# Expert up projection with the weights on the stationary side and a per-tile weight copy

**Trace summary.** How to read it: one execution, slowest core, us unless ns; L and a number is a source line. 1 busy time by engine, 2 the same in 40 slices (tenths; PEclk the granted TensorE clock), 3 DMA queues, 4 the chain that set the end, 5 groups by cost and what they waited for, 6 DMA issues and landing times.

```text
span 284.8 us, 5474 instructions
## 1 busy us (share of the span) xinstructions
PE 232.5 (82%) x1146; PEld 157.0 (55%) x1147; DVE 187.3 (66%) x578; ACT 126.3 (44%) x321; POOL 118.7 (42%) x185
## 2 busy tenths in 40 slices
PE   7697999876966965846999999999999999999200
PEld 4331435563763644713557777777777777776100
DVE  1653677889798896464585777677766767767053
ACT  2243566663463654405212455555455544555100
POOL 4090204346647548425500144444444444444430
PEclk9777799978679777596899999999999999999755
DMA  6899700001100001992312011121111111110093
GB/s 187 230 404 357 205 3 0 1 10 31 39 9 28 28 9 37 382 363 107 94 56 50 20 50 47 47 55 47 43 44 54 50 47 50 42 50 11 0 326 117
DMA packets 20208, 26.56 MB, mean 93 GB/s; under 512 B 4367, under 2 KB 14612, under 8 KB 19938
## 3 DMA queue, kind: packets, MB, share of 16 engines
q1 hardware_dynamic: 17794, 22.16, 24.3%
q0 software_dynamic: 2400, 4.24, 4.6%
HBM read 20.24 MB, written 6.86 MB: 95 GB/s over the span
## 4 chain that ended last, share of the span: by engine, by line
PE 66%; DVE 12%; DMA 7%; issue 6%; ACT 4%; POOL 2%; SPq 1%; POOLq 0%; DVEq 0%; ACTq 0%
PE bank L1132 11%; PE bank L1134 10%; PE bank L1141 10%; PE bank L979 7%; PE bank L1151 5%; PE bank L955 3%; PE bank L985 3%; PE bank L1108 3%; DMA slots<-payload,slot_i 2%; PE bank L937 2%; PE bank L1007 2%; DMA wv_sb<-in_L_xattn_W_v 2%; DVE topf L723 2%; PE bank L902 2%; PE bank L1015 2%
## 5 line engine op out<-in xcount | busy, mean ns | idle before, releaser
L428 POOL DMA_INDIRECT chosen<-yt,meta x43 | 42.2, 981 | 65.0 <-DMA chosen<-yt,meta 42.7
L410 POOL DMA_INDIRECT slots<-payload,slot_i x32 | 31.5, 983 | 29.6 <-ACT payload L565 20.8
L593 ACT ACTIVATE hidT<-bank 128x384 f32<-128x384 f32 x43 | 21.1, 491 | 50.3 <-PE bank L1151 50.3
L1141 PEld LDWEIGHTS bank<-we_sb,hidT 128*128 128x128 f32 x258 | 35.4, 191 | 12.7 <-issue 1.8
L883 DVE TENSOR_TENSOR work<-work 128x384 f32<-128x384 f32 x43 | 24.0, 558 | 22.2 <-ACT work L596 22.1
L1141 PE MATMUL bank<-we_sb,hidT 128*128 x258 | 35.9, 275 | 1.3 <-ACT hidT L593 1.3
L1132 PE MATMUL bank<-we_sb,tokT 128*128 x86 | 36.3, 504 | 0.0
L1134 PE MATMUL bank<-we_sb,tokT 128*128 x86 | 34.8, 486 | 0.0
L868 DVE TENSOR_TENSOR work<-bank,room 128x384 f32<-128x384 f32 x43 | 24.0, 558 | 8.7 <-issue 7.5
L388 POOL TENSOR_TENSOR pr<-ex,srec 128x512 f32<-128x512 f32 x16 | 16.6, 1044 | 29.2 <-DVE srec L686 29.0
L979 PE MATMUL bank<-room,prT 128*128 (+1 forms) x128 | 25.8, 368 | 2.2 <-ACT prT L513 1.9
(11 more groups left out here) (170 smaller groups left out, 410.3 us busy)
## 6 DMA issues: line engine op xcount, KB each, us to landing
we_sb<-in_L_ffn_We SPq DMA_DIRECT2D x1, 4608.0 KB, 16.2
room<-in_L_ffn_be SPq DMA_DIRECT2D x1, 3072.0 KB, 10.8
tok<-slots SPq DMA_DIRECT2D x43, 65.0 KB, 1.8
room<-chosen SPq DMA_DIRECT2D x8, 256.0 KB, 4.5
room<-in_L_ffn_be SPq DMA_DIRECT2D x1, 1536.0 KB, 9.1
room<-in_x SPq DMA_DIRECT2D x1, 1024.0 KB, 7.7
out_dram<-room SPq DMA_DIRECT2D x8, 128.0 KB, 2.1
slots<-pad_row SPq DMA_DIRECT2D x13, 65.0 KB, 1.9
```

The costliest lines, as they stand in the source:

```text
L410: g.indirect_dma_start(out=slots[:, :], out_offset=bass.IndirectOffsetOnAxis(ap=slot_i[:, par, j, k:k + 1], axis=0), in_=payload[:, par, j ...
L428: g.indirect_dma_start(out=chosen[:, :], out_offset=bass.IndirectOffsetOnAxis(ap=meta[:, v, 1:2].bitcast(U32), axis=0), in_=yt[:, v, :], i ...
L1141: ins = t.matmul(bank[4][:, 0:D], hidT[:, par, c * P:(c + 1) * P], w[:, c, :], start=(c == 0), stop=(c == RC - 1))
```

**Old kernel.**

- time, median of 3 runs (lowest to highest): 282.92 us (282.9 to 286.57)
- the profiled execution's own time: 286.51 us
- its span in the trace: 284.8 us
- TensorE matmul busy: 232.5 us (82%)
- TensorE weight load busy: 157.0 us (55%)
- VectorE busy: 187.3 us (66%)
- ScalarE busy: 126.3 us (44%)
- GpSimd busy: 118.7 us (42%)
- TensorE's share of the chain that ended last: 66%

**Computes.**

```python
D, E, HS, HR = 128, 12, 256, 384
def _geglu(h):
    a, g = jnp.split(h, 2, axis=-1)
    return a * jax.nn.gelu(g, approximate=False)
ys = _geglu(xf @ Ws1 + bs1) @ Ws2 + bs2                  # shared expert
logits = (xf @ Wr + br) / TAU
top_val, top_idx = jax.lax.top_k(logits, 2)
top_w = jax.nn.softmax(top_val, axis=-1)
...
h = jnp.einsum('nd,edh->enh', xf, We1) + be1[:, None, :]  # We1: 12 x 128 x 768
act = _geglu(h)
yE = jnp.einsum('enh,ehd->end', act, We2) + be2[:, None, :]
yr = jnp.einsum('end,ne->nd', yE, w)
return (ys + yr).reshape(B, T, Dm)
```

**Modification.** The weights of the up projection become the stationary side, in six blocks of 128 columns, and the tokens the moving side, so that the hidden row comes out already transposed. Its biases are then one per partition: they are transposed once, at the end of attention, and stored behind each expert's weights. VectorE copies each tile's 768 weight columns and 6 bias columns into one of two fixed buffers. The GELU takes its bias in the activation, three blocks a tile; bias and product of the other half are one VectorE instruction for each block. The hidden transposes, their copy, the two bias additions and the broadcast of the first biases to 128 partitions are gone. On TensorE the order within a turn becomes: up projection of this tile, down projection of the tile one back, turn the tokens of the next tile.

```diff
-        hidT = sb("hidT", [P, 2, HR])
+        HB = HE + 2 * RC
+        we1_sb = sb("we1_sb", [P, E, HB])
+        w_now = sb("w_now", [P, 2, HB])
...
 ACT, tile(i, u):
                 if on(i, -1, TILES):
                     keep_tokT(i + 1, 1 - par)
-                if on(i, 1, TILES):
-                    act.wait_ge(S["hidT_pe"], i)
-                    since(act, i, 3, S["y_pe"], i - 2)
-                    a.activation(hidT[:, 1 - par, :], bank[6][:, 0:HR], ACT.Copy).then_inc(S["hidT_done"], 1)
                 if on(i, 0, TILES):
-                    act.wait_ge(S["gb_done"], i + 1)
-                    a.activation(gel[:, par, 0:HR], gel[:, par, 0:HR], ACT.Gelu).then_inc(S["gelu_done"], 1)
+                    act.wait_ge(S["g_pe"], i + 1)
+                    act.wait_ge(S["w_done"], i + 1)
+                    since(act, i, 2, S["hid_done"], RC * (i - 1))
+                    for c in range(RC):
+                        a.activation(gel[:, par, c * P:(c + 1) * P], bank[par][:, c * P:(c + 1) * P], ACT.Gelu,
+                                     bias=w_now[:, par, HE + RC + c:HE + RC + c + 1]).then_inc(S["gelu_done"], 1)
...
 DVE:
+            def copy_weights(k, par):
+                since(dve, k, 2, S["a_pe"], k - 1)
+                since(dve, k, 2, S["hid_done"], RC * (k - 1))
+                v.tensor_copy(w_now[:, par, :], pick(we1_sb, expert_of(k))).then_inc(S["w_done"], 1)
 
             def tile(i, u):
                 par = u % 2
-                if on(i, 0, TILES):
-                    b1 = pick(b1_all, expert_of(i))
-                    dve.wait_ge(S["g_pe"], i + 1)
-                    v.tensor_tensor(gel[:, par, 0:HR], bank[par][:, 0:HR], b1[:, HR:HE], ALU.add
-                                    ).then_inc(S["gb_done"], 1)
-                    dve.wait_ge(S["a_pe"], i + 1)
-                    since(dve, i, 2, S["hidT_pe"], i - 1)
-                    v.tensor_tensor(hid[:, par, :], bank[2 + par][:, 0:HR], b1[:, 0:HR], ALU.add
-                                    ).then_inc(S["ab_done"], 1)
+                if on(i, 1, TILES):
+                    dve.wait_ge(S["a_pe"], i)
+                    since(dve, i, 3, S["y_pe"], i - 2)
+                    for c in range(RC):
+                        dve.wait_ge(S["gelu_done"], RC * (i - 1) + (c + 1))
+                        v.scalar_tensor_tensor(out=hid[:, 1 - par, c * P:(c + 1) * P], in0=bank[3 - par][:, c * P:(c + 1) * P],
+                                               scalar=w_now[:, 1 - par, HE + c:HE + c + 1], in1=gel[:, 1 - par, c * P:(c + 1) * P],
+                                               op0=ALU.add, op1=ALU.mult).then_inc(S["hid_done"], 1)
                 if on(i, 2, TILES):
...
                     v.tensor_tensor(yt[:, w, :], bank[4][:, 0:D], b2, ALU.add).then_inc(S["yb_done"], 1)
-                if on(i, 0, TILES):
-                    dve.wait_ge(S["gelu_done"], i + 1)
-                    dve.wait_ge(S["ab_done"], i + 1)
-                    v.tensor_tensor(hid[:, par, :], hid[:, par, :], gel[:, par, 0:HR], ALU.mult
-                                    ).then_inc(S["hid_done"], 1)
+                if on(i, -1, TILES):
+                    copy_weights(i + 1, 1 - par)
+
+            copy_weights(0, 0)
             tile_steps(dve, tile)
...
 PE, tile(i, u):
                 if on(i, 0, TILES):
-                    e_up = expert_of(i)
-                if on(i, -1, TILES):
-                    turn_tokens(i + 1, (u + 1) % 4)
-                if on(i, 0, TILES):
-                    w1 = pick(we1_sb, e_up)
+                    pe.wait_ge(S["w_done"], i + 1)
                     pe.wait_ge(S["tokT_done"], i + 1)
-                    t.matmul(bank[par][:, 0:HR], tokT[:, par, :], w1[:, HR:HE], start=True, stop=True
-                             ).then_inc(S["g_pe"], 1)
-                    t.matmul(bank[2 + par][:, 0:HR], tokT[:, par, :], w1[:, 0:HR], start=True, stop=True
-                             ).then_inc(S["a_pe"], 1)
-                if on(i, 2, TILES):
-                    w = pick(we2_sb, expert_of(i - 2))
-                    pe.wait_ge(S["hidT_done"], i - 1)
-                    since(pe, i, 3, S["yb_done"], i - 2)
-                    for c in range(RC):
-                        ins = t.matmul(bank[4][:, 0:D], hidT[:, par, c * P:(c + 1) * P], w[:, c, :], start=(c == 0),
-                                       stop=(c == RC - 1))
-                    ins.then_inc(S["y_pe"], 1)
+                    for out, lo, signal in ((bank[par], HR, "g_pe"), (bank[2 + par], 0, "a_pe")):
+                        for c in range(RC):
+                            ins = t.matmul(out[:, c * P:(c + 1) * P], w_now[:, par, lo + c * P:lo + (c + 1) * P],
+                                           tokT[:, par, :], start=True, stop=True)
+                        ins.then_inc(S[signal], 1)
                 if on(i, 1, TILES):
-
-                    pe.wait_ge(S["hid_done"], i)
-
+                    w = pick(we2_sb, expert_of(i - 1))
+                    since(pe, i, 2, S["yb_done"], i - 1)
                     if isinstance(i, int) and i == 1:
                         pe.wait_ge(S["yS_done"], 4)
                     for c in range(RC):
-                        ins = t.transpose(bank[6][:, c * P:(c + 1) * P], hid[:, 1 - par, c * P:(c + 1) * P],
-                                          ident[:, :])
-                    ins.then_inc(S["hidT_pe"], 1)
+                        pe.wait_ge(S["hid_done"], RC * (i - 1) + (c + 1))
+                        ins = t.matmul(bank[4][:, 0:D], hid[:, 1 - par, c * P:(c + 1) * P], w[:, c, :], start=(c == 0),
+                                       stop=(c == RC - 1))
+                    ins.then_inc(S["y_pe"], 1)
+                if on(i, -1, TILES):
+                    turn_tokens(i + 1, (u + 1) % 4)
```

More of the change, by code:

```diff
@@ L73, in flamingo_block @@
         room = sb("room", [P, sum(sizes)])
-        b1_all = room[:, 0:E * HE].rearrange("p (e n) -> p e n", e=E)
-        b2_all = room[:, E * HE:E * (HE + D)].rearrange("p (e n) -> p e n", e=E)
+        b2_all = room[:, 0:E * D].rearrange("p (e n) -> p e n", e=E)
         x_sb = room[:, 0:sizes[0]].rearrange("p (b j d) -> p b j d", b=B + 2, j=J)
@@ L94, in flamingo_block @@
         ws2_sb = sb("ws2_sb", [P, SC, D])
-        we1_sb = sb("we1_sb", [P, E, HE])
+        HB = HE + 2 * RC
+        we1_sb = sb("we1_sb", [P, E, HB])
+        w_now = sb("w_now", [P, 2, HB])
+        b1_raw = sb("b1_raw", [E, HE])
         we2_sb = sb("we2_sb", [P, E, RC, D])
@@ L209, in flamingo_block @@
         up_pe gel_done hidS_done yS_pe yS_done
-        tokT_pe tokT_done meta_done g_pe a_pe gb_done ab_done gelu_done hid_done hidT_pe hidT_done y_pe yb_done yt_done
+        b1T_pe b1T_done w_done tokT_pe tokT_done meta_done g_pe a_pe gelu_done hid_done y_pe yb_done yt_done
         fin_a fin_pool stored""".split()
@@ L285, in _ @@
             sp.dma_start(ws2_sb[:, :, :], Ws2.rearrange("(c p) n -> p c n", p=P)).then_inc(S["ld_ws"], 16)
-            sp.dma_start(we1_sb[:, :, :], We1.rearrange("e d n -> d e n")).then_inc(S["ld_we"], 16)
+            sp.dma_start(b1_raw[:, :], be1).then_inc(S["ld_b1"], 16)
+            sp.dma_start(we1_sb[:, :, 0:HE], We1.rearrange("e d n -> d e n")).then_inc(S["ld_we"], 16)
             sp.dma_start(we2_sb[:, :, :, :], We2.rearrange("e (c p) n -> p e c n", p=P)).then_inc(S["ld_we"], 16)
@@ L290, in _ @@
             sp.dma_start(slots[E * CAP:E * CAP + P, :], pad_row[:, :]).then_inc(S["pads_stored"], 16)
[L291 to L294, removed]
             sp.wait_ge(S["scores_pe"], NT)
@@ L297, in _ @@
             sp.wait_ge(S["xb_done"], B)
[L298 to L302, removed]
+            sp.dma_start(room[:, 0:E * D], be2.rearrange("e n -> (e n)").partition_broadcast(P)).then_inc(S["ld_b2"], 16)
             sp.wait_ge(S["pad_ready"], 1)
@@ L523, in step @@
             def step(s, par):
+                if isinstance(s, int) and s == B:
+                    act.wait_ge(S["b1T_pe"], 1)
+                    a.activation(we1_sb[:, :, HE:HB].rearrange("p e c -> p c e"),
+                                 bank[4][:, 0:2 * RC * E].rearrange("p (c e) -> p c e", e=E), ACT.Copy
+                                 ).then_inc(S["b1T_done"], 1)
                 if on(s, 2):
@@ L859, in _ @@
             dve.wait_ge(S["table_done"], 2)
-            dve.wait_ge(S["ld_b1"], 16)
-            dve.wait_ge(S["ld_b2"], 32)
+            dve.wait_ge(S["b1T_done"], 1)
+            dve.wait_ge(S["ld_we"], 16)
+            dve.wait_ge(S["ld_b2"], 16)
+            def copy_weights(k, par):
+                since(dve, k, 2, S["a_pe"], k - 1)
+                since(dve, k, 2, S["hid_done"], RC * (k - 1))
+                v.tensor_copy(w_now[:, par, :], pick(we1_sb, expert_of(k))).then_inc(S["w_done"], 1)
             def tile(i, u):
                 par = u % 2
-                if on(i, 0, TILES):
-                    b1 = pick(b1_all, expert_of(i))
-                    dve.wait_ge(S["g_pe"], i + 1)
```

(15 more changed lines are left out.)

**Estimate beforehand.** The prediction took TensorE to bound the expert stage: removing 0.33 us of transposes but lengthening 0.11 to about 0.75 makes a turn 2.74 us, 0.31 more, or 13 us over 43 tiles, giving 296 us, range 288 to 307.

**After the run.** New time over old: 1.0998, so slower.

The changed kernel takes 315.9 us (median of four runs, 312.51 to 319.15), and the kernel before 284.75 us in the same comparison (four runs, 282.9 to 286.63). The ratio is 1.0998, with a 95% interval of 1.0822 to 1.1175, so the change made it about 10% slower.

A forecast was written before the change was run, and what follows sets the result against it.

The forecast's parts named there:

- the round trip from TensorE to ScalarE's copy and back: TensorE's order: transpose 0.27, ScalarE's copy 0.27 and two hand-overs at 0.11, about 0.75 us in place of 0.11.
- the same in blocks of 128 columns: Up projection on TensorE: as many columns stream at the down projection's rate per column, so its 1.32 us stays.
- The turn that the prediction built from these parts: TensorE's turn after the change: 0.75 + 1.32 + 0.67 = 2.74 us, 0.31 us more than before.
- the turn before: One TensorE turn of the old kernel, taken by starts as 2.43 us, with 0.33 for the hidden transposes.
- The first weight copy: Start of the expert stage: VectorE's first copy of weights delays it by some 2 us.
- the shorter end: End of the expert stage: a shorter drain gives back the some 2 us lost at the start.
- just in time: VectorE's row: products, bias sum and weight copy end about 2.6 us after the next token copy, soon enough.
- a slip: VectorE's row ending later than needed, which would add 0.1 or 0.2 us a turn.
- The weight copy: VectorE's new copy of 774 columns, twice the 384 that take 0.56 us, so about 1 us.
- The fear that TensorE's clock would fall with the gaps: TensorE: with gaps of 0.6 us in each turn the clock may not stay full, stretching the range upward.
- the strongest way to be wrong: Round trip overlaps the down projection, TensorE full at 2.1 us a turn, 269 us; faster by over 2%: 0.07.

**Why the prediction was wrong.**

**The main cause.** The change was about 10% slower (315.9 us against 284.75 us in the same comparison) because it moved one transpose, the token turn of the next tile, from the head of TensorE's turn to its end, right ahead of the matmuls that need its result. With that transpose put back and everything else of the change kept, the kernel took 265.58 us, 6.5% less than before (ratio 0.9354, interval 0.9077 to 0.9631). With that move alone made in the old kernel, it took 313.54 us in one run. The expert stage itself, where the clock was full in every trace, took 109.7 us before and 140.9 after, 91.3 with the transpose put back, and 135.5 in the old kernel with the transpose late.

**What was right.** The prediction said slower, by the round trip from TensorE to ScalarE's copy and back that now stands in TensorE's order, and put 0.75 us on it. It measured 0.73 to 0.81 us. The up projection was said to cost the same in blocks of 128 columns: with TensorE full it took 1.34 us, against 1.32. The turn that the prediction built from these parts, 2.74 us, is nearly what the kernel shows when only the round trip is left in it: 2.84 us with the GELUs ahead of the token copy. That this kernel's total, 296.18 us in one run, equals the forecast of 296 is luck: the turn before was taken 0.10 us too short as well (2.43 us from one turn, where the mean is 2.53), and the two errors cancel in the difference. The first weight copy and the shorter end were also as said: TensorE waited 1.7 us for that copy, and from the last up projection to the last down projection it took 3.15 us in place of 5.34.

**What was wrong.** The prediction was 296 us, with 307 at the top of its range; the kernel took 315.9 us. The step that failed is the one on VectorE: that products, bias sum and weight copy end "just in time", with 0.1 or 0.2 us a turn for a slip. It compared only the end of that row, the weight copy, with the up projection that needs it. The link that came too late stands in its middle. The bias sum reads the one PSUM bank that the next down projection overwrites, so the down projection waits for it. The chain is as follows. The GELU of a tile stands behind the copy of the next tile's tokens in ScalarE's order, so it starts 2.98 us after its own up projection (218.31 to 221.29); with the two swapped it is 1.02 us (200.18 to 201.20). The three products follow the GELUs, the bias sum follows the products, and it ends at 223.13 us, 0.18 us after the up projection of that turn could have given way (221.54 and 1.41); the hand-over to TensorE takes another 0.25. The down projection then starts 1.82 us after the up projection on average (1.84 in this turn) where 1.41 are enough, and its own six matmuls take 0.77 us where they take 0.67 without a wait ahead. Together that is 0.51 us a turn. Cutting the chain at either end takes it away: a turn fell from 3.35 us to 2.84 with the GELUs first, and to 2.83 with the bias sum ahead of the products.

About half of the 0.51 us is a gap inside that row, which the prediction did not have either. In the hardware loop the bias sum starts 0.18 to 0.30 us after the products, behind the load of the expert's number. In the turns ahead of the loop it starts at once, and a turn with the same order takes 3.08 us there, 0.27 less. This is a comparison within one trace; no run took the gap away alone.

The Trainium skill, page "PSUM — Partial Sum Buffer", section "Engine vs sequencer instructions", says that the queues of ScalarE and VectorE are strict FIFO and that matmuls start in program order. The trace agrees: a GELU that could start 1.02 us after its up projection started after 2.98, only behind the token copy, and one swap in ScalarE's order was worth 0.51 us.

**The sum, as measured.** One turn, the work for one tile, took 2.53 us before. A full TensorE needs 2.12 with the rest of the change: 0.41 less. The three hidden transposes are 0.33 of it, and the longer turn at the loop's branch, which is gone, 0.10; the up projection gives back 0.02. The round trip adds 0.71 (2.83 less 2.12) and the late down projection 0.51, which gives 3.34; the trace has 3.35. The turns ahead of the loop are shorter (15.14 us for the five from 152.71 to 167.85), and so is the end behind the last up projection, by 2.2 us, so the stage grew by 31.2 us and not by 43 times 0.82, which is 35.

**Sizes that did not matter.** The weight copy was put at about 1 us and took 0.565; TensorE does not wait for it in the steady loop. The Trainium skill, page "VectorE: DVE Perf Modes", section "Mode 2×_2P — use both read ports for one tensor", says that a copy within SBUF can move two float32 elements per cycle where an operation on two tensors moves one. The trace agrees: 774 columns copied in 565 ns, and 384 columns of a product of two tensors in SBUF, in the kernel before, in 558 ns. The fear that TensorE's clock would fall with the gaps was not borne out: the granted clock stayed at 1.00, the 2.4 GHz level, with TensorE busy for 15.70 of 20 us.

**The way to the other side.** The prediction named a full TensorE at 2.1 us a turn and 269 us as the strongest way to be wrong. The reason that it gave, a round trip that overlaps with the down projection, did not come about. But 2.12 us a turn, and 265.58 us in all, is what the rest of the change is worth with the transpose in its old place.

**What to carry to other kernels.**

When a diff changes an engine's program order, walk the loop once for every wait in it, and not only for the last link of each row: a buffer that is freed in the middle of a row can be what holds the next turn. A small producer whose result makes a round trip through another engine belongs a full stage ahead of its consumer, with independent work between; here 0.11 us of TensorE work in the wrong place cost 1.2 us a turn. When a change bundles a new layout with a new order, measure them apart: without the late transpose the change gained 6.5%, and the late transpose alone, in one run, lost 9 to 11% against the runs of the old kernel.

**What the runs showed of the hardware that was not expected.**

The load of the expert's number into a register of VectorE takes 0.30 us, twice a tile, and inside the hardware loop it can stand open. In the turns ahead of the loop of the changed kernel the bias sum (L883) follows the products (L875) at once, as in the timeline of one of them:

```profile
158.84 0.87 DVE L875 SCALAR_TENSOR_TENSOR work<-bank,w_now,work 128x128 f32<-128x128 f32 x3 [1.06 <-ACT work L594]
159.73 0.29 DVE L883 TENSOR_TENSOR yt<-bank,room 128x128 f32<-128x128 f32 x1
```

The products end at 159.71 us and the sum starts at 159.73. In the loop the sum starts 0.27 to 0.30 us after them in three turns of four, and 0.18 or 0.19 in the fourth. The chain of waits, of which this is one turn (start, us, what), shows the load (DVEq L855) there:

```profile
199.00 0.06 DVE work L875
199.05 0.03 issue
199.09 0.31 DVEq L855
...
199.62 0.30 DVE yt L883
199.92 0.23 issue
200.15 0.93 PE bank L1149 x6
```

On the binding chain such a gap lengthens the turn. The four turns ahead of the loop that have a bias sum take 3.08 us on average (155.52 to 167.85), those in the loop 3.35; within the loop, from 181.50 us on, the turns with the short gap take 3.23 or 3.24 us and the others 3.32 to 3.42. Off the chain it costs nothing: with TensorE full, VectorE idles 0.37 us ahead of a weight copy and no turn gets longer. Why the load is hidden ahead of the loop was not tried.

After a wait, TensorE's next matmuls come a little slower: six that take 0.67 us behind a full queue took 0.77 behind a wait, and twelve that take 1.34 took 1.41.
